# A decay scan by channel rows instead of by time lanes, in an eight-core recurrent layer

**Profile.** The page is one execution under the profiler, slowest core; times in us unless marked ns, Lnnn a source line. Parts: engine busy times, 40 slices in busy tenths (PEclk is TensorE's granted clock), DMA queues, the critical chain, the costliest instruction groups (busy, mean ns, idle before and its releaser), DMA issues. The chain is left out here.

```text
span 1533.9 us, 12088 instructions; the slowest of 8 cores (1513.2 to 1533.9 us)
## 1 busy us (share of the span) xinstructions
PE 827.8 (54%) x3762; PEld 363.5 (24%) x3834; DVE 580.5 (38%) x993; ACT 469.5 (31%) x628; POOL 109.3 (7%) x182
## 2 busy tenths in 40 slices
PE   2632210068855699999606953331077879796200
PEld 0110000024422355544202321110033334331000
DVE  0058989110000106671062557675702000000597
ACT  4532222112121221222113433243233333328221
POOL 0002222000000000111100000010000000000000
PEclk9999999998978899999857976665589999899555
DMA  3438888762444614551194433214153444410287
GB/s 96 152 109 268 264 248 261 194 216 90 139 127 135 226 68 148 175 179 58 36 255 127 120 83 100 64 29 136 49 170 110 124 125 122 122 44 0 76 245 226
DMA packets 79104, 211.66 MB, mean 138 GB/s; under 512 B 11200, under 2 KB 11200, under 8 KB 79040
## 3 DMA queue, kind: packets, MB, share of 16 engines
q1 hardware_dynamic: 54432, 139.57, 32.3%
q0 software_dynamic: 15392, 53.49, 10.2%
q10 hardware_dynamic: 9216, 17.83, 3.7%
HBM read 166.81 MB, written 39.85 MB: 135 GB/s over the span
## 5 line engine op out<-in xcount | busy, mean ns | idle before, releaser
L996 PE MATMUL rgo_ps<-mov_rg,rgo_wbf 128*128 128x512 bf16 x1003 | 241.7, 403 | 252.4 <-ACT sr_sb L962 96.9
L392 PE MATMUL g1ps<-mov_kv,g1wbf 128*128 128x512 bf16 (+1 forms) x1505 | 256.8, 332 | 108.5 <-DMA mov_kv<-sxk 43.9
L822 ACT ACTIVATE rgo_wbf<-rgo_mw 128x512 bf16<-128x512 f32 x192 | 119.9, 632 | 276.8 <-DMA rgo_mw<-wr 97.8
L996 PEld LDWEIGHTS rgo_ps<-mov_rg,rgo_wbf 128*128 128x128 bf16 x1024 | 104.4, 103 | 389.7 <-issue 283.3
L392 PEld LDWEIGHTS g1ps<-mov_kv,g1wbf 128*128 128x128 bf16 x1536 | 132.4, 100 | 232.8 <-issue 116.1
L996 PE MATMUL rgo_ps<-wkv_sb,rgo_wbf 128*128 128x512 bf16 x502 | 117.5, 395 | 21.6 <-ACT sr_sb L972 12.3
L392 PE MATMUL g1ps<-xn_sb,g1wbf 128*128 128x512 bf16 x502 | 110.3, 379 | 3.5 <-DVE g1wbf L253 3.0
L256 DVE CAST g1wbf<-g1mwstg 128x1024 bf16<-128x1024 f32 x24 | 16.7, 694 | 242.1 <-PE g1ps L392 92.2
L320 ACT ACTIVATE g1row<-g1ps 128x512 f16<-128x512 f32 (+1 forms) x96 | 44.5, 492 | 147.0 <-PE g1ps L392 135.8
L560 PE MATMUL ps_sc<-fs_a,ones 128*1 128x512 f16 x64 | 32.3, 609 | 87.2 <-ACT fs_a L605 87.2
L996 PEld LDWEIGHTS rgo_ps<-wkv_sb,rgo_wbf 128*128 128x128 bf16 x512 | 51.5, 101 | 87.6 <-issue 32.2
(11 more groups left out here) (118 smaller groups left out, 855.0 us busy)
## 6 DMA issues: line engine op xcount, KB each, us to landing
g1mwstg<-wf SPq DMA_DIRECT2D x64, 512.0 KB, 5.0
g1mwstg<-wk SPq DMA_DIRECT2D x32, 512.0 KB, 6.4
g1mwstg<-wv SPq DMA_DIRECT2D x32, 512.0 KB, 4.9
rgo_mw<-wr SPq DMA_DIRECT2D x64, 256.0 KB, 3.3
rgo_mw<-wg SPq DMA_DIRECT2D x64, 256.0 KB, 3.3
rgo_mw<-wo SPq DMA_DIRECT2D x64, 256.0 KB, 3.3
xstg<-x SPq DMA_DIRECT2D x16, 576.5 KB, 4.4
xst<-x SPq DMA_DIRECT2D x16, 512.0 KB, 4.9
```

Of the source, the lines that this page charges most:

```text
L392: mm = e.matmul(bank[:, :t1 - t0], wbf[hh % 2][:, ic, oc * 128:(oc + 1) * 128], s["mov"][:, ic, t0:t1], start=(ic == 0), stop=(ic == CH - 1))
L822: e.activation(wbf[ss % 2][:, ic, :], mwstg[jj % 2][:, :], AF.Copy).then_inc(sem["scs"], 1)
L996: mm = e.matmul(bank[:, :t1 - t0], wbf[ss % 2][:, ic, oc * 128:(oc + 1) * 128], phs[p]["mov"][:, ic, t0:t1], start=(ic == 0), stop=(ic == ...
```

**Starting point.**

- median of 2 runs: 1564.29 us (1543.12 to 1585.46)
- the profiled execution's own time: 1535.9 us
- its span, slowest core (others from 1513.2): 1533.9 us
- TensorE matmul busy: 827.8 us (54%)
- VectorE busy: 580.5 us (38%)
- ScalarE busy: 469.5 us (31%)
- TensorE matmuls of this stage (line 996): first at 818.3 us, last phase from 1257.0 us

**Computes.**

```python
r = xr @ Wr.T
k = xk @ Wk.T
v = xv @ Wv.T
g = sigmoid(xg @ Wg.T)
w = exp(-exp(time_decay)); eu = exp(time_first)
# scan over t, per channel, from a = b = 0
out = (a + eu*exp(k_t)*v_t) / (b + eu*exp(k_t))
a, b = w*a + exp(k_t)*v_t, w*b + exp(k_t)
s = layernorm((sigmoid(r) * out * g) @ Wo.T) * ln_g + ln_b
y = x + s * silu(xn @ ternary(Wf).T + bias)
```

**Change tried.** The scan goes by channel block: each of 16 rows holds all 1152 tokens of 128 channels and is scanned by one instruction for the numerator and one for the denominator, from a zero state; the warm-up tokens of `exp(k)` are multiplied by `cs` first (zero on a core that starts a sequence). Four row buffers replace two lane buffers, the decay is read by a broadcast of one column, and VectorE's order becomes chain of row i, and then quotient and gate product of row i-4 ahead of it. ScalarE makes the reciprocal of row i at group 4 + 2i (before: of lane l at group 4 + 3l), 1024 columns at a time.

```diff
-    w_rep = e0(nc.sbuf_tensor("w_rep", [128, CH, LANE], F32))
...
-        NSG = 6
+        NSG = 8
...
+        NROW = 4
+        ekr = [ec(nc.sbuf_tensor("r_ekr%d" % i, [128, T_ALL], F16))
+               for i in range(NROW)]
...
+        v_events = []
+        for i in range(CH + NROW):
+            cj = i - NROW
+            if 0 <= cj < CH:
+                v_events.append(("q", cj))
+                v_events.append(("sr", cj))
+            if i < CH:
+                v_events.append(("chain", i))
         for k in range(NGp):
+            v_events.append(("gmul", k))
...
+        RP = {ci: min(4 + 2 * ci, NRG - 1) for ci in range(CH)}
...
-            for ci in range(CH):
-                e.tensor_tensor_scan(za[:, ci, 1:1 + LANE], w_rep[:, ci, :],
-                                     vb[:, ci, :], carry_a[:, ci:ci + 1],
-                                     OP.mult, OP.add)
...
+                if kind == "chain":
+                    m = l % NROW
+                    e.wait_ge(sem["st%d" % (l % 2)], st_row[l])
+                    e.drain()
+                    e.tensor_scalar(ekr[m][:, 0:LANE], ekr[m][:, 0:LANE],
+                                    cs_sb[:, 0:1], None, OP.mult)
+                    e.drain()
+                    e.tensor_tensor(vvr[m][:, :], ekr[m][:, :],
+                                    vvr[m][:, :], OP.mult)
+                    e.drain()
+                    wbc = w_sb[:, l:l + 1].broadcast_to([128, T_ALL])
+                    e.tensor_tensor_scan(zar[:, 1:], wbc, vvr[m][:, :],
+                                         0.0, OP.mult, OP.add)
+                    e.tensor_tensor_scan(zbr[:, 1:], wbc, ekr[m][:, :],
+                                         0.0, OP.mult, OP.add)
+                    e.drain()
+                    e.scalar_tensor_tensor(vvr[m][:, LANE:], vvr[m][:, LANE:],
+                                           eu_sb[:, l:l + 1],
+                                           zar[:, LANE:T_ALL],
+                                           OP.mult, OP.add)
+                    inc(e.scalar_tensor_tensor(ekr[m][:, LANE:],
+                                               ekr[m][:, LANE:],
+                                               eu_sb[:, l:l + 1],
+                                               zbr[:, LANE:T_ALL],
+                                               OP.mult, OP.add), "sden")
...
+                for ci_ in recip_at.get(g, []):
+                    eb = ekr[ci_ % NROW]
+                    e.wait_ge(sem["sden"], b["sden"] + ci_ + 1)
+                    e.activation(eb[:, LANE:], eb[:, LANE:], AF.Ln)
+                    e.drain()
+                    inc(e.activation(eb[:, LANE:], eb[:, LANE:],
                                      AF.Exp, scale=-1.0), "srd")
```

More of the change, by code:

```diff
@@ L73, in build_nc @@
     eu_sb = e0(nc.sbuf_tensor("eu_sb", [128, CH], F32))
-    w_rep = e0(nc.sbuf_tensor("w_rep", [128, CH, LANE], F32))
-    ones_lane = e0(nc.sbuf_tensor("ones_lane", [128, LANE], F32))
     ones16 = e0(nc.sbuf_tensor("ones16", [128, 1], F16))
@@ L92, in _ @@
         def _(e):
-            e.memset(ones_lane[:, :], 1.0)
             e.memset(ones16[:, :], 1.0)
             inc(e.memset(onesK1[:, :], 1.0), "sv")
-            e.wait_ge(sem["ss"], b["ss"] + 1)
-            e.drain()
-            for ci in range(CH):
-                e.tensor_scalar(w_rep[:, ci, :], ones_lane[:, :],
-                                w_sb[:, ci:ci + 1], None, OP.mult)
         @blk.scalar
@@ L722, in build_nc @@
                  for i in range(2)]
-        NSG = 6
+        NSG = 8
         sgst = [ec(nc.sbuf_tensor("rgo_sg%d" % i, [128, 512], BF16))
                 for i in range(NSG)]
[L726 to L733, removed]
+        NROW = 4
+        ekr = [ec(nc.sbuf_tensor("r_ekr%d" % i, [128, T_ALL], F16))
+               for i in range(NROW)]
+        vvr = [ec(nc.sbuf_tensor("r_vvr%d" % i, [128, T_ALL], F16))
+               for i in range(NROW)]
+        zar = ec(nc.sbuf_tensor("zar", [128, 1 + T_ALL], F32))
+        zbr = ec(nc.sbuf_tensor("zbr", [128, 1 + T_ALL], F32))
         ps = [ec(nc.psum_tensor("rgo_ps%d" % i, [128, 512], F32))
@@ L763, in build_nc @@
             CVs[ss], CSs[ss] = cv, cs_
[L765 to L782, removed]
-        for k in range(NGp):
[L784 to L788, removed]
+        v_events = []
[6 more added lines that the diff above has]
+                v_events.append(("chain", i))
+        for k in range(NGp):
+            v_events.append(("gmul", k))
         svord = {}
         i = 0
[L792 to L796, removed]
+        for kind, l in v_events:
+            if kind != "chain":
+                i += 1
+                svord[(kind, l)] = i
         NSV = i
+        RP = {ci: min(4 + 2 * ci, NRG - 1) for ci in range(CH)}
         swtot = [b["sw0"], b["sw1"]]
@@ L806, in build_nc @@
         sttot = [b["st0"], b["st1"]]
[L807 to L810, removed]
+        st_row = {}
+        for ci in range(CH):
+            sttot[ci % 2] += 32
+            st_row[ci] = sttot[ci % 2]
         cnt["st0"], cnt["st1"] = sttot[0], sttot[1]
@@ new lines, in _ @@
+            for ci in range(CH):
+                if ci >= NROW:
+                    e.wait_ge(sem["sv"], b["sv"] + svord[("q", ci - NROW)])
+                elif ci >= 2:
+                    e.wait_ge(sem["sden"], b["sden"] + ci - 1)
+                stp = "st%d" % (ci % 2)
+                e.dma_start(ekr[ci % NROW][:, :],
+                            sek[ci, :, :]).then_inc(sem[stp], 16)
+                e.dma_start(vvr[ci % NROW][:, :],
+                            svd[ci, :, :]).then_inc(sem[stp], 16)
@@ L896, in _ @@
         @blk.vector
         def _(e):
-            e.memset(carry_a[:, :], 0.0)
-            e.memset(carry_b[:, :], 0.0)
+            e.memset(zar[:, 0:1], 0.0)
+            e.memset(zbr[:, 0:1], 0.0)
             e.drain()
[L901 to L931, removed]
@@ new lines, in _ @@
+            for kind, l in v_events:
+                if kind == "chain":
[23 more added lines that the diff above has]
+                                               OP.mult, OP.add), "sden")
+                elif kind == "q":
+                    m = l % NROW
+                    e.wait_ge(sem["srd"], b["srd"] + l + 1)
+                    e.drain()
+                    inc(e.tensor_tensor(wkv_sb[:, l, :],
+                                        vvr[m][:, LANE:],
+                                        ekr[m][:, LANE:],
+                                        OP.mult), "sv")
+                elif kind == "sr":
+                    e.wait_ge(sem["sev"], b["sev"] + (l + 1) * ntc)
+                    e.drain()
+                    inc(e.tensor_tensor(wkv_sb[:, l, :],
+                                        wkv_sb[:, l, :],
+                                        sr_sb[:, l, :], OP.mult), "sv")
+                else:
+                    _p, sl_g, oc_g, tj_g = g_info(NR + l)
+                    t0k, t1k = TC_OWN[tj_g]
+                    ocg_k = sl_g * OSL + oc_g
+                    e.wait_ge(sem["sev"], b["sev"] + NR + l + 1)
+                    e.drain()
+                    inc(e.tensor_tensor(wkv_sb[:, ocg_k, t0k:t1k],
+                                        wkv_sb[:, ocg_k, t0k:t1k],
+                                        sgst[l % NSG][:, :t1k - t0k],
+                                        OP.mult), "sv")
@@ L935, in _ @@
             recip_at = {}
-            for l in range(1, NL + 1):
-                recip_at.setdefault(SR[l], []).append(l)
+            for ci in range(CH):
+                recip_at.setdefault(RP[ci], []).append(ci)
             for g in range(NG):
@@ L949, in _ @@
                     emit_cast(e, jj)
-                for l in recip_at.get(g, []):
-                    eb = ekb[l % 2]
-                    e.wait_ge(sem["sden"], b["sden"] + l)
-                    e.activation(eb[:, :, :], eb[:, :, :], AF.Ln)
+                for ci_ in recip_at.get(g, []):
+                    eb = ekr[ci_ % NROW]
+                    e.wait_ge(sem["sden"], b["sden"] + ci_ + 1)
+                    e.activation(eb[:, LANE:], eb[:, LANE:], AF.Ln)
                     e.drain()
-                    inc(e.activation(eb[:, :, :], eb[:, :, :],
+                    inc(e.activation(eb[:, LANE:], eb[:, LANE:],
                                      AF.Exp, scale=-1.0), "srd")
```

**Effect.** The kernel now needs 5.1% less time.

The kernel after takes 1466.64 us (median of 12 runs, 1449.63 to 1524.68), the kernel before 1544.65 us (10 runs) beside it. The ratio is 0.9489, with a 95% interval from 0.9437 to 0.9540, so the change takes off about 79 us.

A forecast was written before the change was run, and what follows sets the result against it. It took ScalarE, for which TensorE waits, to bound this stage: 84 us of waits less 26 of reciprocals is 58, from the profiled 1536 us about 1480. It predicted 1484 us, range 1455 to 1530.

The forecast's parts named there:

- ScalarE sets the pace: In this stage TensorE stands still 96.9 us for ScalarE to empty PSUM banks, so ScalarE's time is nearly all on the path.
- The price of sixteen reciprocals: On ScalarE, sixteen reciprocals instead of eight: 16 x 4.8 = 77 us against 8 x 6.4 = 51, 26 us more.
- its 4.8: Forecast us for one reciprocal of 1024 columns on ScalarE, with its pair of table loads, paid sixteen times.
- The cost of a row: On VectorE, scan of 1152 2.5 us, scalar_tensor_tensor 1.2, a row about 10 with multiplies; ScalarE needs 57 for four rows.
- The strongest case against: Broadcast decay slows VectorE's long scan: a row takes 25 us, stage about 60 us longer, kernel 1600 us; slower: chance 0.05.
- 84 less 26: ScalarE's 84.2 us of waits for VectorE before reciprocals go, less 26 us of added reciprocal work: 58 us gained.
- nearly all on the path: Nearly all of the 58 us shortens the kernel, since TensorE waits for ScalarE in this stage.
- as it is: The second and third matmul phases were forecast to stay as they are.

**Why the prediction was right, and where its sum fell short.**

**The main cause is that VectorE runs ahead.** Before, VectorE began the scan of the next lane only after the reciprocal of the last had come back, and ScalarE, whose order also holds the weight casts and the emptying of PSUM banks, stood 84.2 us for it, on each of the eight cores; TensorE stood behind ScalarE. With rows that don't depend on each other, four row buffers and VectorE's order changed to run ahead, these waits are 0. Two runs separate this from the cheaper scan. The old 128-token lanes with one lane of lead took 1473.8 us, 0.952 of the kernel before (the full change: 0.949), and had 14.0 us of such waits. The new rows without any lead had 89.6 us of waits and took 1551.8 us, 1.004 of the kernel before. That run's whole time also holds 24.7 us of dearer reciprocals; what shows that the cheaper scan gave nothing by itself is that the waits were no shorter with it. Whether the cheaper scan is needed to keep the lead was not separated: with dear lanes and one lane of lead 14.0 us of waits stayed, with cheap rows and four buffers none, and there the tightest row was ready 4.7 us ahead of ScalarE (core 1).

**That ScalarE sets the pace was right.** The forecast reasoned that TensorE waits for ScalarE in this stage, so ScalarE's microseconds count in full. TensorE's wait for emptied banks fell from 96.9 to 48.0 us. Making the reciprocals in pairs took 20.5 us of table loads out and brought 10.7 us of waits in, and the third phase began 10.6 us sooner, beside 9.8 by that sum. The same pairs with 88 needless drains on ScalarE, some 25 us, took 15 us longer from the stage's start to the end than the kernel after (14 by the same kind of sum).

**The price of sixteen reciprocals was right.** 26 us were forecast. A reciprocal of 1024 columns takes 4.79 us with its two table loads, one of 2048 columns 6.49, so 16 x 4.79 less 8 x 6.49 is 24.7 us. The parts that the forecast named (1.05 us twice and 1.28 twice) add up to 4.66 and not to its 4.8; that 4.8 was nearer is luck, since the rest is short gaps that it didn't name. On the Trainium skill: "ScalarE: Activation LUTs", section "What ACT_TABLE_LOAD costs", gives about 1283 ns for a table load, and the trace agrees (1283); it adds about 1380 ns of drain to each switch, which this trace does not show, since the load starts 0.02 us after the instruction ahead of it ends and the next activation starts 1.29 us after the load's start.

**The cost of a row was right.** The forecast gave 2.5 us for a scan of 1152 and 1.2 for the scalar_tensor_tensor; they take 2.56 and 1.28. A chain is 8.8 us, and with its two products a row is 10.4 (forecast 10). ScalarE's slab with four rows is 54.65 us (forecast 57). The strongest case against, a broadcast decay that makes the long scan slow, did not occur: sixteen scans of 128 tokens took 6.12 us, 0.38 each, and nine times that is 3.4 us for the same 1152 tokens. On the Trainium skill: "DVE: opcode table, instruction layouts, handler registers and perf-mode slots", section "Datapath and trigger behaviour", says that the built-in scan runs at half throughput. The trace bears that out beside the scalar_tensor_tensor: from 128 to 1152 columns a scan grows from 0.46 to 2.56 us, 2.05 ns a column, and from 128 to 1024 columns a scalar_tensor_tensor from 0.345 to 1.28 us, 1.05 ns a column.

**What failed is the size of the sum.** It was put as 84 less 26, 58 us, "nearly all on the path", with about 1480 us and a stated 1484. The measured gain is 79 us, so 1466.6 us lies inside the range and the forecast gain is three quarters of it. It started from the profiled 1536 us, one of the quicker executions; the median beside the result is 1544.65, from which the same 58 us give 1487, so part of the closeness of about 1480 to the measured 1466.6 is luck. Most of the difference is three small terms which the sum took as unchanged. On one core (core 1 of both traces), from the first emptied bank to the end of the first phase:

| term | us |
|---|---|
| waits for VectorE at the reciprocals | -84.2 |
| fourteen visits of 4.79 for eight of 6.49 | +15.1 |
| the casts of three slabs, 34.3 + 33.1 + 33.4 against 31.2 + 32.3 + 32.1 | -5.2 |
| sum | -74.3 |
| measured, 251.3 to 176.5 | -74.8 |

The other two reciprocals fall in the second phase, which is 10.1 us longer on this core. The first missed term is the casts, 5.2 us on this core and 4.0 on the mean of the eight: ScalarE waits in them for the weight tiles, and these arrive sooner. The second is the stage's start, 5.7 us on the mean of the cores: the first bank is emptied after 82.5 us instead of 88.2. The third lies in the second phase, which the forecast left "as it is": it holds 9.6 us of the reciprocals, which the forecast had counted, but it grew by 5.9 only, since the change also gives the second gate eight buffers instead of six and a wait of 3.5 us of ScalarE for VectorE is gone. No run changed this alone, but the kernel with lanes and a lead kept six such buffers and this wait, and its second phase took as long as before (155.6 us against 156.0). On the mean of the cores -84.2, +24.7, -4.0, -5.7 and -3.5 add up to -72.7, beside -73.4 measured up to the third phase. The last 5 of the 79 us lie outside this stage, within the scatter of its start from one profile to the next.

Why the start is shorter is only partly settled. In the first 55.9 us of the stage core 1 moves 211 GB/s before, 11.8 MB, and in the 49.8 us after 217 GB/s, 10.8 MB. Three lanes of 1.05 MB (`exp(k)` and `v`) are loaded there against four rows of 0.59, 0.8 MB less, which at that rate is an estimated 4 us. In support of bytes as the cause, the run with one more lane loaded early emptied its first bank 6.7 us later than the kernel before. Reading the lanes in pieces of 4 KB instead of 256 bytes halved the landing time of `exp(k)` (7.3 to 3.7 us) but left the first emptied bank at 88.9 us. Nothing was run that changed the bytes alone. The shorter casts in the middle are not explained by a run either: three slabs take 96.4 to 98.5 us in the five profiles with rows and 100.0 to 101.9 in the three with lanes, so they go with the layout, and by the run with 4 KB pieces their length is not the reason.

**What to carry to other kernels.**

Where two engines hand work back and forth in fixed program orders, look for the wait of the engine that sets the pace, and ask whether the other one could have had its part ready. Moving the producer one tile ahead, with one more buffer, may be worth as much as a whole new tiling of its work; here it brought the time to 0.952 of the kernel before, and the new tiling with its lead to 0.949. Price every item that goes into the pacing engine's order, table loads and drains too, since there nothing hides them; and take what the producer saves in busy time for no gain until it shortens such a wait.

**What the runs showed that was not expected.**

A drain in front of each bank evacuation on ScalarE, with nothing to wait for, stretched the pitch of the evacuations from 0.48 us to 0.73 (first and third phase) and 0.79 (second phase). Over 88 of them that is some 25 us, more than the 20.5 us of table loads that the same edit had saved.

A load of 512 KB whose source lies in 4 KB pieces landed in 3.7 us (`exp(k)`) and 5.9 (`v`), instead of the 7.3 and 8.5 us of 256-byte pieces (medians, core 1), and the weight casts beside it hardly noticed: three slabs of casts took 100.0 us against 100.7 (mean of 8 cores).

With two more gate buffers, in a phase that the change was not about, a 3.5 us wait of ScalarE is gone. Where one engine sets the pace, such a row among its waits is worth a look before the change is priced.
